# The two score matmuls of a biased key-tile pair issued together, ahead of the pair's four bias matmuls

## The chip, the cores and the metric

The kernel runs on the eight cores of one Trainium2 chip. Two cores share a batch; each takes every second token of it as its queries, and no core waits for another. The metric is the device time of the slowest core in microseconds (us), as a median over runs.

## What is computed

A transformer layer on x of shape 4 x 2048 x 256: layer norm, then attention with 16 heads of 16 channels, and beside it a feed-forward block with binarised weights.

```python
energy = jnp.einsum('bhqd,bhkd->bhqk', q, k)
rel = jnp.clip(pos[:, None] - pos[None, :] + (N - 1), 0, bias_table.shape[0] - 1)
energy = energy + bias_table[rel].transpose(2, 0, 1)[None]
att = jax.nn.softmax(energy / (scaling * temp), axis=-1)
out = jnp.einsum('bhqk,bhkd->bhqd', att, v)
...
x = x + attn(xn) + ffn(xn)
```

The position index is clipped to a table of 499 rows, so the bias varies over a narrow band of query and key positions only and is one constant elsewhere. The kernel subtracts that constant, and adds a bias only in the tiles that the band touches.

## The kernel before

Everything is written engine by engine, with semaphores by hand. Each core has 1024 queries. A *round* is one head and one chunk of 512 queries: 32 rounds, two for each head (`c = 0` and `c = 1`). `schedule()` makes one list of steps (`STEPS`) sorted by due time; every engine walks this same list in its order and does its own part of each step, so the order on each engine is fixed before the run.

In each round two things go on, for different rounds at the same time.

- **Maxima.** 16 units: TensorE multiplies 128 queries with 512 keys into one of three PSUM banks (`max_unit`, line 506), and VectorE reduces that bank to one maximum for each query (`reduce_unit`, line 925; line 922 where a bias is added first). TensorE may fill a bank again once the unit three places earlier is reduced (`max_slot`).
- **Exponentials.** One round later, 8 pairs of key tiles. `scores` (line 527) multiplies the keys of a tile with the 512 queries, one matmul for each tile of the pair. The operands have 50 rows (three parts of 16 channels and two rows that subtract the row's maximum). The first tile of a pair has its operands on partitions 0 to 49, the second on partitions 64 to 113, so the two use the two halves of the array's rows; the maxima's units alternate between the same halves (48 rows). A pair fills two neighbouring banks, and there are two such pairs of banks (`RING_BANKS`). ScalarE takes both banks in one exponential of 128 x 1024 (line 724); `times_v` (line 550) multiplies four exponentials with the values at a time, as matmuls that write 32 rows of one bank each.

The bias band touches the last two pairs of the rounds with `c == 0` (`near`). There each tile gets two more matmuls on its first 128 columns (the *narrow* pair) or its first 256 (the *wide* pair), line 534: `flip16` as weights, all 128 rows, and the high and low part of the bias as moving data, added into the tile's bank. Such a pair is two score matmuls and four bias matmuls; there are two such pairs for each head, 32 in all. ScalarE's exponential waits for the last matmul of a pair alone (`ring_ready`).

Between these, the list has other work for TensorE: the feed-forward's first layer (`hidden`, lines 589 and 590, into the score banks, taken by ScalarE's Gelu), which the due times put right ahead of the narrow pair of heads 3, 4, 7 and 8 (counted from 0); its second layer (`ffn_out`, lines 600 and 601, into a bank of the maxima), of which one step comes between the two pairs of head 5 and one between those of head 15; and the sums of the weighted values (`sum_att`, line 560). After head 14 no maxima are left, so the pairs of head 15 have no unit beside them.

Of the kernel before, what the change touches and what calls it, by code (L numbers as in the profile page):

```python
# [19 lines left out]
P = 128  # L20
# [15 lines left out]
OT = OWN // P  # L36
# [8 lines left out]
SLOTS = 3  # L45
# [18 lines left out]
TILES = QT  # L64
# [111 lines left out]
def build(nc, x, wq, bq, wk, bk, wv, bv, wp, bp, tab, temperature, w1t, b1, w2t, b2, out):  # L176
    with ExitStack() as ctx:
        def sb(name, shape, dt=F32):
            return ctx.enter_context(nc.sbuf_tensor(name, shape, dt))

        def sem(name):
            return ctx.enter_context(nc.semaphore(name))
# [7 lines left out]
        flip16 = sb("flip16", [P, P], F16)  # L190
# [55 lines left out]
        k_stack = sb("k_stack", [P, SLOTS, OWN], F16)  # L246
# [28 lines left out]
        ps = ctx.enter_context(nc.psum_tensor("ps", [P, 8, CHUNK], F32))  # L275
# [21 lines left out]
        bias16_loaded = [sem(f"bias16_loaded{s}") for s in range(2)]  # L297
        unit_ready, unit_done = sem("unit_ready"), sem("unit_done")
        peak_ok, peak_split = sem("peak_ok"), sem("peak_split")
        peak_loaded = [sem(f"peak_loaded{s}") for s in range(2)]  # L300
# [21 lines left out]
        def head_round(h):  # L322
            return h // QCHUNKS, h % QCHUNKS
# [115 lines left out]
        def _(pe):  # L439
# [70 lines left out]
            def ring_slot(place):  # L510

                if place < 2:
                    pe.wait_ge(prep_taken, PREP)
                at_least(pe, ring_taken, place - 1)
                return RING_BANKS[place % 2]

            def scores(place, tiles):

                bank = ring_slot(place)
                for b, tile in enumerate(tiles):  # L520
                    h, half, i = tile // TILES, tile % 2, (tile % TILES) // 2
                    n, c = head_round(h)
                    if tile % TILES == 0:
                        pe.wait_ge(peak_loaded[h % 2], 16 * 2 * (h // 2 + 1))
                    rows = slice(HALF * half, HALF * half + MROWS)
                    near = c == 0 and i >= OT - 2
                    last = pe.matmul(ps[:, bank + b, :], k_stack[rows, n % SLOTS, i * P:(i + 1) * P],  # L527
                                     q_stack[rows, n % SLOTS, c * CHUNK:(c + 1) * CHUNK], start=True, stop=not near)
                    if near:

                        pe.wait_ge(bias16_loaded[n % 2], 16 * (n // 2 + 1))
                        width = (i - (OT - 2) + 1) * P
                        for part in range(2):
                            last = pe.matmul(ps[:, bank + b, 0:width], flip16[:, :],  # L534
                                             bias_exp[:, n % 2, 2 * half + part, 2 * P - width:2 * P],
                                             start=False, stop=part == 1)
                last.then_inc(ring_ready, 1)
# [101 lines left out]
            for kind, args in STEPS:  # L639
                if kind == "max":  # L640
                    max_unit(*args)
                elif kind == "exp":
                    scores(*args)
                elif kind == "pv":
                    times_v(*args)
                elif kind == "sum":
                    sum_att(*args)
                elif kind == "turn":
                    turn_peak(*args)
                elif kind == "v":  # L650
                    values(*args)
                elif kind == "late":
                    late_qk(*args)
                elif kind == "alpha":
                    alphas(*args)
                elif kind == "hidden":
                    hidden(*args)
                elif kind == "y":
                    ffn_out(*args)
                elif kind == "o_turn":  # L660
                    turn_o(*args)
                elif kind == "project":
                    project_o(*args)
# [576 lines left out]
```

## Time and profile before

| | |
|---|---|
| median of 3 runs | 474.81 us (473.87 to 475.31) |
| profiled execution, slowest core (4): first to last instruction | 472.9 us |
| the other cores' spans in that execution | 468.9 to 472.4 us |
| TensorE matmul busy | 434.2 us (92%) |
| TensorE weight loads busy (beside matmuls) | 138.6 us (29%) |
| VectorE busy | 380.7 us (80%) |
| ScalarE busy | 352.6 us (75%) |
| GpSimd busy | 202.0 us (43%) |

The profile is one execution, from the first to the last instruction of a core. Its own time from outside is not listed; against the median of the runs 1.9 us lie around the span. Matmuls are pipelined, and each is listed from its start to a modelled end, so two that follow each other overlap in the list: what a matmul costs is read from the distance between starts. Busy shares are averages over the whole span.

### The profile page before, as it was taken

How to read it: one execution, taken by the hardware profiler on the slowest of the kernel's cores; microseconds unless marked ns; L12 is line 12 of the kernel's file. 1: busy time of each engine (PE TensorE's matmuls, PEld its weight loads, DVE VectorE, ACT ScalarE, POOL GpSimd, SP SyncE).
4: the chain of work that ended last, by engine and by line, in shares of the span. 5: the costliest groups of instructions: out<-in, count | busy, mean ns of one | idle time of the engine just before them, and what ended most of it. 6: DMA issues, size and time to landing. Idle time of an engine off the chain costs nothing.

```text
span 472.9 us, 8367 instructions; the slowest of 8 cores (468.9 to 472.9 us)
## 1 busy us (share of the span) xinstructions
PE 434.2 (92%) x2924; PEld 138.6 (29%) x2924; DVE 380.7 (80%) x818; ACT 352.6 (75%) x377; POOL 202.0 (43%) x288
## 2 busy tenths in 40 slices
PE   0387998999999999999999999999999999999996
PEld 0233642222223222253223222222222222223534
DVE  1976868999996987958996978999999999999123
ACT  3466667878788889846788889878878787878480
POOL 8148166222222594846222684852222222223252
PEclk9998998999999999999999999999999999999999
DMA  6913423231314122140313131232231413100002
GB/s 174 271 36 86 73 44 71 78 79 34 90 23 91 24 68 45 35 78 2 91 31 83 23 89 25 36 78 44 70 72 41 90 26 90 23 2 1 2 1 89
DMA packets 26777, 28.51 MB, mean 60 GB/s; under 512 B 5376, under 2 KB 19456, under 8 KB 26736
## 3 DMA queue, kind: packets, MB, share of 16 engines
q1 hardware_dynamic: 26736, 27.99, 26.7%
q8 instruction: 23, 0.38, 0.3%
q14 instruction: 18, 0.15, 0.1%
HBM read 20.36 MB, written 1.20 MB: 46 GB/s over the span
## 4 chain that ended last, share of the span: by engine, by line
PE 53%; DVE 38%; issue 4%; ACT 3%; DMA 2%; SPq 1%; ACTq 0%
DVE peaks L925 32%; PE ps L550 14%; PE ps L506 13%; PE ps L527 6%; PE ps L462 4%; PE ps L534 3%; PE ps L484 3%; PE ps L600 2%; DMA bqk_col<-in_bk 2%; PE ps L620 2%; PE ps L589 2%; PE ps L601 1%; PE ps L590 1%; ACT exps L724 1%; PE ps L560 1%
## 5 line engine op out<-in xcount | busy, mean ns | idle before, releaser
L724 ACT ACTIVATE exps<-ps,exp_scale 128x1024 f32<-128x1024 f32 x256 | 272.4, 1112 | 69.8 <-PE ps L527 47.9
L925 DVE TENSOR_REDUCE peaks<-ps 128x1 f32<-128x512 f32 x448 | 281.9, 680 | 23.1 <-PE ps L506 21.9
L506 PE MATMUL ps<-k_stack,q_stack 48*128 48x512 f16 x512 | 164.9, 386 | 6.6 <-DVE peaks L925 3.2
L527 PE MATMUL ps<-q_stack,k_stack 50*128 50x512 f16 x512 | 147.7, 382 | 2.0 <-ACT q_part L695 0.7
L550 PE MATMUL ps<-exps,v_ones 128*32 128x512 f32 x1024 | 136.4, 605 | 0.0
L1143 POOL TENSOR_SCALAR peak_rest<-peak 128x4 f32<-128x4 f32 x32 | 7.1, 222 | 205.0 <-DVE peak L930 205.0
L506 PEld LDWEIGHTS ps<-k_stack,q_stack 48*128 48x128 f16 x512 | 41.3, 93 | 170.9 <-DVE peaks L925 137.6
L922 DVE CUSTOM_DVE_ANT_0 ps<-ps,bias_max 128x512 f32<-128x512 f32 x64 | 43.5, 702 | 19.5 <-PE ps L506 19.5
L1117 POOL TENSOR_TENSOR early<-early 128x512 f16<-128x512 f32 x32 | 37.1, 1159 | 2.5
L1048 POOL TENSOR_TENSOR early<-early,zero_col 128x512 f16<-128x512 f32 x32 | 33.3, 1039 | 11.4 <-DVE x_in L949 7.7
L527 PEld LDWEIGHTS ps<-q_stack,k_stack 50*128 50x128 f16 x512 | 30.5, 94 | 17.3 <-ACT exps L724 6.3
L550 PEld LDWEIGHTS ps<-exps,v_ones 128*32 128x32 f32 x1024 | 20.1, 108 | 29.8 <-issue 29.8
L731 ACT ACTIVATE early<-ps 128x512 f32<-128x512 f32 x32 | 19.2, 600 | 3.5 <-PE ps L550 3.5
L534 PE MATMUL ps<-bias_exp,flip 128*128 128x128 f16 (+1 forms) x128 | 21.7, 251 | 0.0
L446 PE MATMUL ps<-ident,early 128*128 128x128 f32 x32 | 6.0, 351 | 14.8 <-ACT early L677 14.8
L1153 POOL TENSOR_TENSOR hid_parts<-early,hid_parts 128x512 f16<-128x512 f32 x16 | 18.5, 1155 | 1.3
L1098 POOL TENSOR_TENSOR k_part<-qk_val,k_part 128x512 f16<-128x512 f32 x8 | 9.7, 1217 | 19.2 <-DVE k_part L841 17.4
L1048 POOL TENSOR_TENSOR hid_parts<-early,zero_col 128x512 f16<-128x512 f32 x16 | 16.6, 1039 | 1.3
L1151 POOL TENSOR_TENSOR early<-early,hid_inverse 128x512 f32<-128x512 f32 x16 | 16.6, 1039 | 0.0
L560 PEld LDWEIGHTS ps<-fold,early 128*128 128x128 f16 x256 | 8.5, 96 | 26.1 <-DVE peaks L925 24.3
L600 PE MATMUL ps<-sign,hid_parts 128*128 128x256 bf16 x64 | 14.5, 273 | 0.7 <-issue 0.6
L601 PE MATMUL ps<-sign,hid_parts 128*128 128x256 bf16 x64 | 14.4, 273 | 0.0
(136 smaller groups left out, 389.1 us busy)
## 6 DMA issues: line engine op xcount, KB each, us to landing
bias_max<-bias_dram SPq DMA_DIRECT2D x16, 640.0 KB, 4.7
bias_exp<-bias_dram SPq DMA_DIRECT2D x16, 256.0 KB, 4.2
x_in<-in_x SPq DMA_DIRECT2D x4, 512.0 KB, 9.7
q_stack<-q_part SPq DMA_DIRECT2D x30, 64.0 KB, 2.3
k_stack<-k_part SPq DMA_DIRECT2D x30, 64.0 KB, 2.3
k_stack<-k_part SPq DMA_DIRECT2D x34, 32.0 KB, 2.0
q_stack<-q_part SPq DMA_DIRECT2D x34, 32.0 KB, 2.0
hid_parts<-in_w1t SPq DMA_DIRECT2D x1, 1024.0 KB, 7.0
```

Of the source, the lines that this page charges most:

```text
L506: pe.matmul(ps[:, max_slot(place), :], q_stack[rows, n % SLOTS, queries], k_stack[rows, n % SLOTS, pair * CHUNK:(pair + 1) * CHUNK], start ...
L527: last = pe.matmul(ps[:, bank + b, :], k_stack[rows, n % SLOTS, i * P:(i + 1) * P], q_stack[rows, n % SLOTS, c * CHUNK:(c + 1) * CHUNK], s ...
L534: last = pe.matmul(ps[:, bank + b, 0:width], flip16[:, :], bias_exp[:, n % 2, 2 * half + part, 2 * P - width:2 * P], start=False, stop=par ...
L550: last = pe.matmul(ps[g * VCOLS:(g + 1) * VCOLS, ATT_BANK, :], v_ones[:, key_tile, n, :], exps[:, tile % RING, :], start=quad == 0, stop=q ...
L600: pe.matmul(dst, hid_high[:, m, cols], sign2[:, m, :], start=m == 0, stop=False)
L601: last = pe.matmul(dst, hid_low[:, m, cols], sign2[:, m, :], start=False, stop=m == HT - 1)
L724: act.activation(exps[:, at:at + len(tiles), :], ps[:, bank:bank + len(tiles), :], ACT.Exp, scale=exp_scale[:, 0:1]).then_inc(ring_taken, 1)
L731: act.activation(att, ps[:, ATT_BANK, :], ACT.Copy).then_inc(att_copied, 1)
L922: dve.tensor_tensor_reduce(out=src, in0=src, in1=near, scale=1.0, scalar=-3.0e38, op0=ALU.add, op1=ALU.max, accum_out=into).then_inc(unit_ ...
L925: dve.tensor_reduce(into, src, AX.X, ALU.max).then_inc(unit_done, 1)
L1048: return pool.tensor_tensor(to, what, zero_col[:, 0:1].to_broadcast([P, what.shape[1]]), ALU.add)
L1117: pool.tensor_tensor(att_parts[:, 1, :], att, att_parts[:, 0, :], ALU.subtract).then_inc(att_split, 1)
```

## The change

In `scores`, a pair's two score matmuls are issued first, one after the other, and then, in the pairs with a bias, the four bias matmuls. Before, each tile's two bias matmuls came right behind its own score matmul. Number, shape, operands and banks of all matmuls stay as they are; the wait for the bias load is asked for once for a pair and stands behind both score matmuls.

```diff
             def scores(place, tiles):

                 bank = ring_slot(place)
-                for b, tile in enumerate(tiles):
-                    h, half, i = tile // TILES, tile % 2, (tile % TILES) // 2
-                    n, c = head_round(h)
-                    if tile % TILES == 0:
-                        pe.wait_ge(peak_loaded[h % 2], 16 * 2 * (h // 2 + 1))
+                h, i = tiles[0] // TILES, (tiles[0] % TILES) // 2
+                n, c = head_round(h)
+                if tiles[0] % TILES == 0:
+                    pe.wait_ge(peak_loaded[h % 2], 16 * 2 * (h // 2 + 1))
+                near = c == 0 and i >= OT - 2
+                for half in range(2):
                     rows = slice(HALF * half, HALF * half + MROWS)
-                    near = c == 0 and i >= OT - 2
-                    last = pe.matmul(ps[:, bank + b, :], k_stack[rows, n % SLOTS, i * P:(i + 1) * P],
+                    last = pe.matmul(ps[:, bank + half, :], k_stack[rows, n % SLOTS, i * P:(i + 1) * P],
                                      q_stack[rows, n % SLOTS, c * CHUNK:(c + 1) * CHUNK], start=True, stop=not near)
-                    if near:
-
-                        pe.wait_ge(bias16_loaded[n % 2], 16 * (n // 2 + 1))
-                        width = (i - (OT - 2) + 1) * P
+                if near:
+
+                    pe.wait_ge(bias16_loaded[n % 2], 16 * (n // 2 + 1))
+                    width = (i - (OT - 2) + 1) * P
+                    for half in range(2):
                         for part in range(2):
-                            last = pe.matmul(ps[:, bank + b, 0:width], flip16[:, :],
+                            last = pe.matmul(ps[:, bank + half, 0:width], flip16[:, :],
                                              bias_exp[:, n % 2, 2 * half + part, 2 * P - width:2 * P],
                                              start=False, stop=part == 1)
                 last.then_inc(ring_ready, 1)
```

TensorE's order at the narrow and the wide pair of a head, with the maxima's units (line 506) between them, before:

```order
L506 MATMUL ps<-k_stack,q_stack 128x512
L527 MATMUL ps<-q_stack,k_stack 128x512
L534 MATMUL ps<-bias_exp,flip 128x128 x2
L527 MATMUL ps<-q_stack,k_stack 128x512
L534 MATMUL ps<-bias_exp,flip 128x128 x2
L506 MATMUL ps<-k_stack,q_stack 128x512 x2
L527 MATMUL ps<-q_stack,k_stack 128x512
L534 MATMUL ps<-bias_exp,flip 128x256 x2
L527 MATMUL ps<-q_stack,k_stack 128x512
L534 MATMUL ps<-bias_exp,flip 128x256 x2
L506 MATMUL ps<-k_stack,q_stack 128x512
L550 MATMUL ps<-exps,v_ones 32x512 x4
```

TensorE at the same place of the changed kernel, whose lines below the edit are one higher:

```order
L506 MATMUL ps<-k_stack,q_stack 128x512
L527 MATMUL ps<-q_stack,k_stack 128x512 x2
L535 MATMUL ps<-bias_exp,flip 128x128 x4
L506 MATMUL ps<-k_stack,q_stack 128x512 x2
L527 MATMUL ps<-q_stack,k_stack 128x512 x2
L535 MATMUL ps<-bias_exp,flip 128x256 x4
L506 MATMUL ps<-k_stack,q_stack 128x512
L551 MATMUL ps<-exps,v_ones 32x512 x4
```

In each pair the second score matmul moved ahead of the first tile's two bias matmuls; nothing else moved. The instructions of VectorE, ScalarE, GpSimd and the DMA queue are the same in the same order.

## Rows read from the trace of the kernel before

**Rows 1.** The page, its first line.

```profile
span 472.9 us, 8367 instructions; the slowest of 8 cores (468.9 to 472.9 us)
```

**Rows 2.** Windows: length; PE, PEld, DVE, ACT, POOL busy us (count); clock; DMA share; GB/s.

```profile
355.90:373.90 18.00, 17.55 (x130) 4.25 (x124) 17.76 (x35) 15.35 (x16) 6.17 (x12) 1.00 0.21 38
351.60:355.90 4.30, 4.30 (x32) 1.31 (x30) 3.35 (x9) 2.52 (x3) 0.00 (x0) 1.00 0.67 151
```

**Rows 3.** Timeline, TensorE, head 11: start us, us from first start to last end.

```profile
351.67 0.39 PE L506 MATMUL ps<-k_stack,q_stack 48*128 48x512 f16 x1
351.68 0.39 PE L527 MATMUL ps<-q_stack,k_stack 50*128 50x512 f16 x1
352.00 0.29 PE L534 MATMUL ps<-bias_exp,flip 128*128 128x128 f16 x2
352.21 0.39 PE L527 MATMUL ps<-q_stack,k_stack 50*128 50x512 f16 x1
...
352.75 0.39 PE L506 MATMUL ps<-k_stack,q_stack 48*128 48x512 f16 x2
352.98 0.38 PE L527 MATMUL ps<-q_stack,k_stack 50*128 50x512 f16 x1
353.29 0.39 PE L534 MATMUL ps<-bias_exp,flip 128*128 128x256 f16 x2
...
354.25 0.39 PE L506 MATMUL ps<-k_stack,q_stack 48*128 48x512 f16 x1
```

**Rows 4.** Timeline, VectorE, head 11; in brackets the idle time before, and its releaser.

```profile
353.18 0.70 DVE L922 CUSTOM_DVE_ANT_0 ps<-ps,bias_max 128x512 f32<-128x512 f32 x1 [0.32 <-PE ps L506]
...
355.99 1.89 DVE L925 TENSOR_REDUCE peaks<-ps 128x1 f32<-128x512 f32 x3 [0.62 <-PE ps L506]
```

**Rows 5.** Groups by line and shape, TensorE: busy us, mean ns of one.

```profile
L534 PE MATMUL ps<-bias_exp,flip 128*128 128x256 f16 x64 | 12.6, 278 | 0.0
...
L534 PE MATMUL ps<-bias_exp,flip 128*128 128x128 f16 x64 | 9.1, 224 | 0.0
```

**Rows 6.** Timeline, TensorE, head 3: a score pair without bias.

```profile
157.12 0.39 PE L527 MATMUL ps<-q_stack,k_stack 50*128 50x512 f16 x2
157.46 0.39 PE L506 MATMUL ps<-k_stack,q_stack 48*128 48x512 f16 x1
```

**Rows 7.** Timeline, TensorE: first and last of eight matmuls of one `hidden` step.

```profile
150.25 0.38 PE L589 MATMUL ps<-xt_high,sign 128*128 128x512 f16 x1
...
151.76 0.38 PE L590 MATMUL ps<-xt_low,sign 128*128 128x512 f16 x1
```

**Rows 8.** Timeline, TensorE's weight loads, one `sum_att`.

```profile
358.05 0.27 PEld L560 LDWEIGHTS ps<-fold,early 128*128 128x128 f16 x8 [0.84 <-DVE peaks L925]
```

**Rows 9.** Timeline, head 3: ScalarE, and the wide pair's first score matmul.

```profile
152.18 1.45 ACT L760 ACTIVATE early<-ps,b_col,gelu_scale 128x512 f32<-128x512 f32 x2 [0.28 <-PE ps L590]
153.65 1.28 ACT L724 ACT_TABLE_LOAD   x1
154.94 4.13 ACT L724 ACTIVATE exps<-ps,exp_scale 128x1024 f32<-128x1024 f32 x4
...
153.68 0.39 PE L527 MATMUL ps<-q_stack,k_stack 50*128 50x512 f16 x1
```

**Rows 10.** Timeline, TensorE, head 5: start of the second-layer step.

```profile
203.38 0.27 PE L600 MATMUL ps<-sign,hid_parts 128*128 128x256 bf16 x1 [0.63 <-issue]
```

**Rows 11.** Timeline, TensorE, head 15: both pairs and what follows each.

```profile
444.75 0.39 PE L527 MATMUL ps<-q_stack,k_stack 50*128 50x512 f16 x1
...
445.73 0.27 PE L600 MATMUL ps<-sign,hid_parts 128*128 128x256 bf16 x1
...
447.57 0.39 PE L527 MATMUL ps<-q_stack,k_stack 50*128 50x512 f16 x1
...
448.86 1.06 PE L550 MATMUL ps<-exps,v_ones 128*32 128x512 f32 x8
```

**Rows 12.** Windows, as in the second group: the first half of the program.

```profile
70.00:80.00 10.00, 8.16 (x39) 2.14 (x37) 7.86 (x20) 8.16 (x10) 6.33 (x7) 0.83 0.40 91
```

## The prediction

> **What bounds the kernel now.** I read the averages last. The span of the profiled execution is 472.9 us [rows 1], and in it no engine is full. So I took the windows first, for one head in the steady part: 18.0 us outside the biased pairs, and the 4.3 us from the unit beside the narrow pair until VectorE has its next input [rows 2]. Outside, VectorE is busy 17.76 of 18.00 us. Its reductions run end to end, and TensorE, though "busy" 17.55, is the one that waits for a bank here and there. In the stretch with the biased pairs it is the other way round: VectorE is busy 3.35 of 4.30 us and waits 0.32 us and then 0.62 us, both times for a unit of line 506 [rows 4]. That unit is late because TensorE, which works in order, has the biased pairs ahead of it. So a microsecond saved on TensorE is worth something in this stretch only, and there it is worth a full microsecond as long as VectorE still has idle time to give: 4.30 - 3.35 = 0.95 us for each head. All the steps behind are counted from VectorE's reductions or from TensorE's matmuls, and move with them.
>
> The timeline of TensorE in this stretch then tells what a pair costs, by the distance between starts. Narrow pair: the unit's matmul starts at 351.67 with the first score matmul beside it (351.68), the next units at 352.75: 1.08 us. Wide pair: from its first score matmul at 352.98 to the next unit at 354.25: 1.27 us [rows 3]. The pieces:
> - From a score matmul (half of the rows) to a bias matmul (all rows): 0.32 us (351.68 to 352.00), 0.31 in the wide pair (352.98 to 353.29).
> - From one bias matmul to the next: the two together last 0.29 us, one 0.22 on 128 columns, so they start 0.07 apart; on 256 columns 0.39 less 0.28, so 0.11 [rows 3, 5]. I take 0.12 there, since 1.27 comes out with it.
> - From the second bias matmul back to one on half the rows: 352.21 - 352.00 - 0.07 = 0.14 to 0.15 us, and 0.20 in the wide pair (1.27 less 0.31, 0.12, 0.32 and 0.12 leaves 0.40 for the two ways back).
> - Two matmuls on the same half: 352.75 to 352.98, 0.22 to 0.23 us apart. On different halves they start together: the unit at 351.67 and the score matmul at 351.68, or the two units at 352.75, listed as two that last 0.39 together [rows 3].
>
> So of 1.08 us the two changes from half rows to all rows take 0.64, and of 1.27 us 0.63; a score matmul in its proper place takes almost nothing.
>
> **The change part by part.** Nothing is added or removed; 32 pairs, two for each of 16 heads, have one change to all rows and one change back fewer, and one more step from bias to bias.
>
> *Score matmul next to score matmul.* In the wide pair both halves are free at the same time, as the two units ahead of it started together, so the two score matmuls start together. A score pair without bias does just that elsewhere: two in 0.39 us [rows 6]. In the narrow pair the unit holds the second tile's half, so the second score matmul starts 0.22 us behind the first.
>
> *Four bias matmuls in a row.* The second and the third now go to different banks. The first layer's step shows what that costs: eight full-row matmuls with a bank change after the fourth start at 150.25 and last at 151.76 [rows 7], seven steps of 0.216 us, so the change of bank costs nothing that shows. I take 0.07 and 0.12 for all three steps. The upper bound is a step like the one from half rows to all rows, 0.32 us, at the bank change.
>
> Here a page speaks against me. The eight weight loads of `sum_att`, of the full 128 x 128 array, are all done in 0.27 us from first start to last end [rows 8], so loads follow each other by less than 0.04 us. The Trainium skill's "TensorE: Matmul & The Clock Gate", section "LDWEIGHTS (loading the stationary operand)", puts a load at its columns over 1.2 GHz, so 107 ns for 128, and bias matmuls that each load their own weights could not start 0.07 us apart; the trace disagrees. By that rule a narrow pair's three steps take 0.32 us and not 0.21, and the sum below would be 6.6 us in place of 7.8 (468.2).
>
> *Narrow pair:* 0.22 + 0.32 + 3 x 0.07 + 0.15 = 0.90 in place of 1.08, 0.18 us saved. *Wide pair:* 0.31 + 3 x 0.12 + 0.20 = 0.87 in place of 1.27, 0.40 us saved. Together 0.58 us a head, less than the 0.95 us that VectorE has idle there, so VectorE takes all of it: of its wait of 0.32 us some 0.14 is left, and of the 0.62 about 0.4 (part of it is used up earlier, where VectorE now runs end to end across the stretch's middle). ScalarE's exponentials become ready earlier by the same 0.18 and 0.58, and the score banks come free earlier.
>
> *The bias wait* is passed once instead of twice, behind both score matmuls. No row shows TensorE waiting for this load; what would be queued behind it is the rest of the pair as before. Nothing.
>
> By heads:
> - **Ten plain heads** (0, 1, 2, 6 and 9 to 14), with the steps of rows 3: 10 x 0.58 = 5.8 us.
> - **Heads 3, 4, 7 and 8**, behind a first-layer step. ScalarE's Gelus last until 152.18 + 1.45 = 153.63, and the wide pair's first score matmul waits for their banks until 153.68 [rows 9]. The narrow pair's 0.18 goes into that wait. The wide pair's 0.40 reaches VectorE at its next 0.62 us wait, but ScalarE, after loading the table of the exponential (1.28 us), runs four exponentials without a gap from 154.94 on, which can't come earlier. The second ends at about 157.05, and the score pair at 157.12 waits for its banks [rows 6, 9]; it stays where it is, and the unit behind it, which can follow by 0.22, comes at 157.34 in place of 157.46, 0.12 earlier. So between 0.12 and 0.40 us reach the rest, by how much slack VectorE has when that unit arrives. I take the middle, 0.25: 4 x 0.25 = 1.0 us.
> - **Head 5.** The second-layer step between its two pairs starts at 203.38 after TensorE was idle 0.63 us [rows 10]: it needs GpSimd's split of the hidden values, so the narrow pair's 0.18 is lost. The wide pair has one unit beside it as the narrow ones have: 0.22 + 0.32 + 0.36 + 0.20 = 1.10 against 1.28: 0.2 us.
> - **Head 15**, where no units are left and VectorE has little to do: narrow pair 445.73 - 444.75 = 0.98, wide pair 448.86 - 447.57 = 1.29 [rows 11]. With both score matmuls together, 0.32 + 0.21 + 0.06 = 0.59 and 0.32 + 0.36 + 0.20 = 0.88: 0.4 each, 0.8 us, all on TensorE's path to the end.
>
> Sum: 5.8 + 1.0 + 0.2 + 0.8 = 7.8 us. The span goes from 472.9 to 465.1, and the median, 1.9 us above it, from 474.8 to **467.0 us**. The sum's own bounds: if heads 3, 4, 7 and 8 kept all 0.58 and head 5 both its savings, 9.3 us (465.5).
>
> **The rivals.**
> *A. The score matmuls do not run side by side* in the wide pairs, but 0.22 us apart as in the narrow ones. Against it: [rows 6], and units of both halves that start together [rows 3]. For it: no row shows two units and then two score matmuls back to back. It takes 0.22 off each of ten plain heads (2.2), 0.22 off both pairs of head 15 (0.4) and some 0.1 off heads 3, 4, 7 and 8, which keep little anyway (0.4); head 5 is counted so already. 7.8 - 3.0 = 4.8 us are left: 470.0 us.
>
> *B. Four bias matmuls in a row do not keep 0.07 us.* At the upper bound, 0.32 at the change of bank, a narrow pair loses 0.25 and a wide one 0.20: a plain head keeps 0.13, heads 3, 4, 7 and 8 some 0.15, head 15 0.35, together about 2.2 us: 472.6. If only the weights' change sets the step, and it is never under the 0.12 us of the wide pairs [rows 3], a narrow pair loses 3 x 0.05; with ten plain heads and head 15 that is 1.7 us: 468.7. [Rows 7] speak against the first form, [rows 8] against the second; the second is the mechanism of the page's rule above.
>
> *C. TensorE is not the bound, and nothing changes:* 474.8. It would be so if VectorE took the same time for a head whatever TensorE does; the 0.32 and 0.62 us in [rows 4] speak against it. The Trainium skill's "Perfetto Trace Analysis", section "Identifying the Most-Contended Engine", has TensorE judged by its weight loads' busy share and not by its matmuls', and the fullest engine optimized first; that would be VectorE here, and the change does not touch it. Over the whole span the trace agrees with that order; in this stretch it does not.
>
> *D. Slower.* Each engine's order is fixed and every step comes no later than before, so the time can rise only if instructions last longer. The one such effect that the trace shows is TensorE's granted clock: 0.83 on average from 70 to 80 us [rows 12], so about a third of those 10 us at the lower level, 1.2 GHz. Half speed for 3.4 us costs at most 1.7 us. If the clock fell so again in stretches with biased pairs, now that TensorE is done with them sooner, then from six times on (6 x 1.7 is more than 7.8 + 1.4) the kernel would be slower; with eight, 474.8 - 7.8 + 13.6 = 480.6 us. Against it: the biased stretch and the one behind it are at 1.00 [rows 2], and in both TensorE is listed as busy almost throughout.
>
> **How the numbers follow.** Forecast (a saving of 6.0 to 9.3 us) 0.77; A 0.09; B 0.07; C 0.04; D 0.03. Within 0.3% (1.4 us) is about what a measurement of this kernel can't tell from no change, by the 1.4 us between its runs. C gives no change, and the first form of B, at 2.2 us, comes near that border; so faster 0.92, same 0.05, slower 0.03. The forecast's own range is 465.5 less half a microsecond of scatter, to 474.8 - 6.0 plus the same: 465.0 to 469.3. A at 470.0 lies above it, so the range is 465.0 to 470.3, which leaves out C, D, the first form of B and tails, under 2 in 10.
>
> **What would show it.** In the changed trace: in a narrow pair score matmuls 0.22 us apart, then four bias matmuls 0.07 apart, and 0.90 us from unit to unit; in a wide pair two score matmuls that start together, and 0.87 us to the next unit. VectorE's waits there at about 0.14 and 0.4 us. In heads 3, 4, 7 and 8 the exponentials behind the table load at the same distance from it as now; in head 5 a longer idle time ahead of line 601 (600 before). The distance between plain heads' stretches shorter by 0.58 us. Score matmuls 0.22 apart in wide pairs would mean A, bias matmuls further apart B, unchanged VectorE waits C. The forecast is wrong if the pairs get shorter as worked out and VectorE's or ScalarE's waits turn up elsewhere in the round, on something that I took to move along.

## The result: 467.28 us in place of 475.06

The changed kernel's median is 467.28 us (466.04 to 467.88, four runs) against 475.06 (473.87 to 476.08, four runs) of the kernel before in the same comparison: ratio 0.9832, 95% interval 0.9809 to 0.9855, a gain of 6.9 to 9.1 us. A second comparison gave 0.9827 (0.9812 to 0.9841). The ratios, here and below, leave out a few disturbed runs; the medians do not. The profiled execution took 467.0 us; its page, as [rows 1]:

```profile
span 464.9 us, 8367 instructions; the slowest of 8 cores (461.7 to 464.9 us)
PE 421.3 (91%) x2924; PEld 136.6 (29%) x2924; DVE 379.9 (82%) x818; ACT 352.5 (76%) x377; POOL 202.0 (43%) x288
```

The work is the same and the span is 8.0 us shorter. The two windows that answer to [rows 2], the stretch with the biased pairs first (length; busy us of PE, PEld, DVE, ACT, POOL; clock; DMA share; GB/s):

```profile
346.90:350.60 3.70, 3.70 (x32) 1.22 (x30) 3.24 (x9) 2.53 (x3) 0.00 (x0) 1.00 0.68 154
350.60:368.60 18.00, 17.56 (x130) 4.26 (x124) 17.76 (x35) 15.35 (x16) 6.17 (x12) 1.00 0.22 43
```

Outside the biased stretch nothing moved: VectorE is busy 17.76 of 18.00 us, as before. Inside, 4.30 us became 3.70, and VectorE's idle time fell from 0.95 to 0.46 us. TensorE's timeline there, which answers to [rows 3]:

```profile
347.01 0.39 PE L506 MATMUL ps<-k_stack,q_stack 48*128 48x512 f16 x1
347.01 0.60 PE L527 MATMUL ps<-q_stack,k_stack 50*128 50x512 f16 x2
347.54 0.40 PE L535 MATMUL ps<-bias_exp,flip 128*128 128x128 f16 x4
347.87 0.39 PE L506 MATMUL ps<-k_stack,q_stack 48*128 48x512 f16 x2
348.10 0.38 PE L527 MATMUL ps<-q_stack,k_stack 50*128 50x512 f16 x2
348.41 0.61 PE L535 MATMUL ps<-bias_exp,flip 128*128 128x256 f16 x4
348.96 0.39 PE L506 MATMUL ps<-k_stack,q_stack 48*128 48x512 f16 x1
349.27 0.64 PE L551 MATMUL ps<-exps,v_ones 128*32 128x512 f32 x4
```

The narrow pair takes 0.86 us from unit to unit (347.01 to 347.87) instead of 1.08, the wide pair 0.86 from its first score matmul to the next unit (348.10 to 348.96) instead of 1.27. The two score matmuls of the wide pair start together: they last 0.38 us together, as one does (row 348.10). The kernel before reached the values (line 550) 2.89 us after the first score matmul at 351.68, the changed one after 2.26:

```profile
354.57 0.64 PE L550 MATMUL ps<-exps,v_ones 128*32 128x512 f32 x4
```

So 0.63 us is taken off this stretch. VectorE got all of it. Its reductions in the changed kernel, which answer to [rows 4]:

```profile
348.05 0.14 DVE L923 DVE_READ_ACCUMULATOR2_ANT peaks<- 128x1 f32 x1
348.30 0.70 DVE L923 CUSTOM_DVE_ANT_0 ps<-ps,bias_max 128x512 f32<-128x512 f32 x1
...
348.91 0.73 DVE L923 CUSTOM_DVE_ANT_0 ps<-ps,bias_max 128x512 f32<-128x512 f32 x1
...
349.56 0.69 DVE L926 TENSOR_REDUCE peaks<-ps 128x1 f32<-128x512 f32 x1
350.70 0.69 DVE L926 TENSOR_REDUCE peaks<-ps 128x1 f32<-128x512 f32 x1 [0.45 <-PE ps L506]
```

and the middle of the same piece before:

```profile
353.79 0.73 DVE L922 CUSTOM_DVE_ANT_0 ps<-ps,bias_max 128x512 f32<-128x512 f32 x1
...
354.68 0.69 DVE L925 TENSOR_REDUCE peaks<-ps 128x1 f32<-128x512 f32 x1
```

The first wait fell from 0.32 us to 0.11 (348.05 + 0.14 to 348.30), 0.21 less. From the last reduction with a bias to the first without, 0.89 us (353.79 to 354.68) became 0.65 (348.91 to 349.56), 0.24 less. The last wait fell from 0.62 to 0.45, 0.17 less. Together 0.62 us.

**Where the 8 us come from.** The work between two heads repeats, so the cleanest measure is a distance inside one trace: from the first score matmul of a head's narrow pair to that of the next head; for head 15, to VectorE's last sum. (From that sum's start to the end of the span it is 3.2 to 4.2 us on the cores of the executions of this study, and head 0's pair comes between 77 and 84 us; both scatter, whatever the kernel. The distance between them does not: it is 388.3 to 388.4 us on all eight cores before, and 379.9 to 380.0 after.)

| per head, us | before | after | change | forecast |
|---|---|---|---|---|
| each of ten plain heads (head 11: 351.68 to 374.20, 347.01 to 368.90) | 22.52 | 21.89 | -0.63 | -0.58 |
| each of heads 3, 4, 7, 8 (head 3: 152.08 to 178.47, 150.49 to 176.63) | 26.39 | 26.14 | -0.25 | -0.25 |
| head 5 | | | -0.21 | -0.2 |
| head 15 to VectorE's last sum (444.75 to 469.73, 437.56 to 461.70) | 24.98 | 24.14 | -0.84 | -0.8 |
| head 0 to the last sum | 388.3 | 380.0 | -8.3 | -7.8 |

### The profile page after: what moved, and what is told of

Same layout as the page of the kernel before. It is cut to its first block, busy times and chain, and to the rows that moved or that the text cites. A ratio compares the mean times of both kernels' runs of the same rounds, so it can differ in the third digit from the quotient of the medians.

```text
span 464.9 us, 8367 instructions; the slowest of 8 cores (461.7 to 464.9 us)
## 1 busy us (share of the span) xinstructions
PE 421.3 (91%) x2924; PEld 136.6 (29%) x2924; DVE 379.9 (82%) x818; ACT 352.5 (76%) x377; POOL 202.0 (43%) x288
## 4 chain that ended last, share of the span: by engine, by line
PE 51%; DVE 36%; ACT 5%; issue 4%; DMA 2%; SPq 1%; ACTq 0%
DVE peaks L926 30%; PE ps L551 14%; PE ps L506 13%; PE ps L527 5%; PE ps L462 4%; ACT exps L725 3%; PE ps L484 3%; PE ps L535 2%; DMA bqk_col<-in_bk 2%; PE ps L601 2%; PE ps L621 2%; PE ps L590 2%; PE ps L602 2%; PE ps L591 1%; PE ps L561 1%
## 5 line engine op out<-in xcount | busy, mean ns | idle before, releaser
L527 PE MATMUL ps<-q_stack,k_stack 50*128 50x512 f16 x512 | 137.9, 381 | 4.5 <-ACT exps L725 2.3
L527 PEld LDWEIGHTS ps<-q_stack,k_stack 50*128 50x128 f16 x512 | 27.7, 94 | 15.3 <-ACT exps L725 8.5
L535 PE MATMUL ps<-bias_exp,flip 128*128 128x128 f16 (+1 forms) x128 | 16.1, 248 | 0.0
```

The lines of the kernel that those rows point to most:

```text
L527: last = pe.matmul(ps[:, bank + half, :], k_stack[rows, n % SLOTS, i * P:(i + 1) * P], q_stack[rows, n % SLOTS, c * CHUNK:(c + 1) * CHUNK] ...
L535: last = pe.matmul(ps[:, bank + half, 0:width], flip16[:, :], bias_exp[:, n % 2, 2 * half + part, 2 * P - width:2 * P], start=False, stop= ...
```

## The experiments

All kernels ran on one chip beside the kernel before, in two sets: e1 to e4, and the changed kernel again with e5 to e7. The table has the ratio of the times to the kernel before in the same set, and the distances above in the trace of each kernel's slowest core (plain head is head 11, whole is head 0 to the last sum, gain is the whole against before; the distances of the changed kernel are those of the section above). In some of them lines stand a few numbers higher.

| kernel | median us | ratio (95%) | plain head | head 3 | head 15 | whole | gain |
|---|---|---|---|---|---|---|---|
| before | 474.1 / 474.8 | | 22.52 | 26.39 | 24.98 | 388.3 | |
| after again | 466.91 | 0.9827 (0.9812-0.9841) | 21.89 | 26.14 | 24.14 | 380.0 | 8.3 |
| e1: narrow pairs alone | 472.97 | 0.9964 (0.9945-0.9982) | 22.30 | 26.39 | 24.55 | 385.8 | 2.6 |
| e2: wide pairs alone | 469.59 | 0.9886 (0.9846-0.9926) | 22.09 | 26.13 | 24.56 | 382.5 | 5.9 |
| e3: other order of banks | 466.50 | 0.9819 (0.9787-0.9851) | 21.88 | 26.14 | 24.14 | 380.0 | 8.3 |
| e4: bias blocks apart | 472.43 | 0.9949 (0.9929-0.9969) | 22.41 | 26.13 | 24.13 | 385.3 | 3.0 |
| e5: wide bias behind the unit | 464.84 | 0.9791 (0.9775-0.9808) | 21.78 | 26.13 | 24.13 | 378.6 | 9.7 |
| e6: before, no table loads | 473.80 | 0.9992 (0.9977-1.0007) | 22.52 | 26.39 | 24.98 | 388.4 | 0.0 |
| e7: after, no table loads | 464.80 | 0.9782 (0.9761-0.9803) | 21.88 | 25.97 | 24.13 | 379.3 | 9.0 |

**Half of the change at a time.** `bias(half)` is the wait and one tile's two bias matmuls; e2 has `OT - 1`.

```diff
+                together = i == OT - 2
                 for half in range(2):
...
-                if near:
...
+                    if near and not together:
+                        last = bias(half)
+                if near and together:
                     for half in range(2):
-                        for part in range(2):
...
+                        last = bias(half)
```

> Only the narrow pair of each head is issued in the new order; the wide pair stays as before. Theory (each change of TensorE from matmuls on half of the rows to matmuls on all rows and back costs 0.3 and 0.15 to 0.2 us, and the new order has one fewer in each pair): a narrow pair takes 0.87 us from unit to unit in place of 1.08, so ten plain heads save 0.21 each and head 15 saves 0.42; heads 3, 4, 7, 8 and 5 lose it in a wait. Together 2.5 us: 475.06 to 472.5. Rival (the gain is the two score matmuls running side by side): in the narrow pair the second one runs 0.22 us behind the first, so only head 15 gains, 0.4 us: 474.6.

> Only the wide pair of each head is issued in the new order; the narrow pair stays as before. Theory: 0.42 us in each of ten plain heads, 0.24 in heads 3, 4, 7 and 8, 0.2 in head 5 and 0.42 in head 15, together 5.8 us: 469.3; with the narrow pairs' 2.5 it adds up to the 8.3 us by which the stretches of the whole change got shorter. Rival (VectorE's idle time there is used up by the first saving that comes): each half alone gives nearly the whole, 7 us or more, and the two halves add up to much more than the whole.

Narrow pairs alone take 0.22 us off a plain head and nothing off head 3; wide pairs alone 0.43 and 0.26. The two gains, 2.6 and 5.9, make up the whole, 8.3, to 0.2 us. In head 15 the narrow pair alone is worth 0.43 us, twice the 0.22 of a plain head; there no unit holds a half, and its two score matmuls start together (the changed kernel's row at 437.56 below). That the narrow pair's saving is worth nothing in heads 3, 4, 7 and 8, as the prediction had it, is shown by e1 itself.

**Does the change of bank cost anything?** The four bias matmuls in the order that changes the bank at every step, instead of once.

```diff
-                    for half in range(2):
-                        for part in range(2):
+                    for part in range(2):
+                        for half in range(2):
```

> The changed kernel with its four bias matmuls taken in turns between the two banks (first tile, second tile, first, second), so three changes of bank in a row of four in place of one. Theory: a change of bank costs TensorE nothing, the four start 0.06 (narrow) and 0.11 us (wide) apart as in the changed kernel, and the time is that of the changed kernel, 467.3. Rival (a change of bank within full-row matmuls costs a step like that from half rows to all rows, 0.3 us): two more such steps of 0.2 to 0.25 us in each pair, which takes back most of the gain: 472 or more.

The two groups of four in head 11 of e3:

```profile
347.65 0.40 PE L535 MATMUL ps<-bias_exp,flip 128*128 128x128 f16 x4
...
348.52 0.61 PE L535 MATMUL ps<-bias_exp,flip 128*128 128x256 f16 x4
```

Four take 0.40 and 0.61 us, to the hundredth what they take in the changed kernel. A change of bank between full-row matmuls costs nothing here.

**Is it the score matmuls side by side, or the bias matmuls in one block?** In e4 the score matmuls stay adjacent, but the second tile's bias matmuls go behind the next unit, where a unit follows the pair.

```diff
                 elif kind == "exp":
-                    scores(*args)
+                    pair = scores(*args)
...
+                        bias(0)
+                        if before_unit:
+                            waiting.append((bias, 1))
+                        else:
+                            bias(1)
```

> The two score matmuls stay together, but the next unit of the maxima, on half of the rows, is put between the first tile's bias matmuls and the second tile's (where no unit follows, in head 15, the four stay together). So the score matmuls run side by side as in the changed kernel, and the number of changes between half rows and all rows is that of before. Theory (these changes are the price): plain heads are back at about their old length, 22.40 us from one to the next in place of 22.51 before and 21.88 changed; about 2.8 us in all: 472.3. Rival (the gain is the score matmuls side by side): plain heads stay at 21.9 us and the time at about 467.5.

Head 11 of e4, TensorE:

```profile
349.46 0.29 PE L539 MATMUL ps<-bias_exp,flip 128*128 128x128 f16 x2
349.68 0.39 PE L508 MATMUL ps<-k_stack,q_stack 48*128 48x512 f16 x1
350.00 0.28 PE L539 MATMUL ps<-bias_exp,flip 128*128 128x128 f16 x2
350.22 0.39 PE L508 MATMUL ps<-k_stack,q_stack 48*128 48x512 f16 x1
350.22 0.60 PE L529 MATMUL ps<-q_stack,k_stack 50*128 50x512 f16 x2
```

From the bias matmuls to a unit it is 0.22 us, and from the unit back to bias matmuls 0.32 again (349.68 to 350.00): a second change to all rows is paid, and a plain head keeps 0.11 us of the 0.63. Heads 3 and 15 keep their gain. The loss of 0.52 us has two parts, though. In e4 the unit ahead holds one half, so the score matmuls of its wide pair are 0.22 us apart (they last 0.60 us together and not 0.38); that part is not from the bias block. The other 0.30 is from the changes of rows. So both count: matmuls on the same rows in one block, and score matmuls that run side by side.

The Trainium skill's "TensorEngine Tiling (Array Packing)", section "Key Properties", says that a change of tiling mode drains TensorE. The trace fits that: a bias matmul comes 0.31 to 0.32 us behind a matmul on half the rows, where a second one on the same half comes 0.22 us behind it.

**Can the remaining wait of VectorE be used?** It still waits 0.45 us, for the first unit behind the values that follow the wide pair (line 506 at 350.27 in the changed kernel). In e5 the unit between the wide pair and the values goes ahead of the pair's four bias matmuls, which stay in one block, so that the values and that later unit come earlier.

```diff
+                            if before_unit and i == OT - 1:
+                                waiting.append((bias, half))
+                            else:
+                                bias(half)
```

> The changed kernel with the unit that follows the wide pair put ahead of the wide pair's four bias matmuls, so that TensorE goes from the bias matmuls straight to the matmuls with the values. Theory (TensorE's changes of kind of matmul are the price of the stretch, and VectorE still waits there): the unit no longer costs a change back and another one; from the unit beside the narrow pair to the values 2.16 us in place of 2.27, so 0.10 us for each of eleven heads and about 1.2 us in all: 466.1; the distance from one plain head to the next 21.78 in place of 21.88. Rival (VectorE, which gets that unit 0.6 us earlier but no unit after it any sooner, is now the bound): no change, 467.3.

> The changed kernel once more, to have it on the same chip and in the same rounds as the three others of this call: 467.3, 0.983 of before.

The last four steps of TensorE in head 11 of e5:

```profile
345.06 0.38 PE L529 MATMUL ps<-q_stack,k_stack 50*128 50x512 f16 x2
345.27 0.38 PE L508 MATMUL ps<-k_stack,q_stack 48*128 48x512 f16 x1
345.58 0.61 PE L539 MATMUL ps<-bias_exp,flip 128*128 128x256 f16 x4
346.12 0.64 PE L558 MATMUL ps<-exps,v_ones 128*32 128x512 f32 x4
```

and VectorE's reduction behind it:

```profile
347.55 0.69 DVE L945 TENSOR_REDUCE peaks<-ps 128x1 f32<-128x512 f32 x1 [0.34 <-PE ps L508]
```

The wait is 0.34 us in place of 0.45, a plain head 21.78 in place of 21.89, and the whole 1.4 us shorter by the trace. Ten plain heads give 1.0 us of it, and head 5, 0.51 us shorter than before in place of 0.21, another 0.3, where 0.10 had been expected. By the ratios e5 (0.9775 to 0.9808) is faster than the changed kernel (0.9812 to 0.9841), so the rival is out. The medians differ by 2.1 us, more than the traces; what makes up the rest is not shown.

**What holds heads 3, 4, 7 and 8 back?** They keep 0.25 us where a plain head keeps 0.63. My theory was the table load ahead of the exponentials. In e6 (on the kernel before) and e7 (on the changed one) the Gelus are replaced by a function that shares a table with the exponential. The values of the feed-forward block differ, the amount of work does not: these 16 activations take 0.77 us each in e6 as in the kernel before.

```diff
-                    last = act.activation(hid[:, m % (HT // 2), :], ps[:, RING_BANKS[place % 2] + b, :], ACT.Gelu,
+                    last = act.activation(hid[:, m % (HT // 2), :], ps[:, RING_BANKS[place % 2] + b, :], ACT.Identity,
```

> The kernel before, with ScalarE's Gelu replaced by Identity with the same scale and bias, so that the loads of ScalarE's table around the Gelus disappear (8 of 10) and the feed-forward's values are others. To be read against the next kernel. Theory: faster than before, as ScalarE reaches the biased pairs of heads 3, 4, 7 and 8 over 1 us sooner each; the size of this alone settles nothing.

> The changed kernel, with the Gelu replaced by Identity in the same way. Theory (in heads 3, 4, 7 and 8 the table load behind the Gelus keeps ScalarE, and with it the score banks, from moving up, and so cuts the wide pair's saving from 0.42 to 0.24 us): without the load these heads are shorter than those of the kernel before without the load by 0.42 us or a little less, and the two kernels are 0.5 to 0.7 us further apart than the two with the load, 8.8 us in place of 8.2. Rival (the rest of the saving is lost elsewhere, on GpSimd's or VectorE's side): these heads differ by 0.24 us as before, and the two kernels by 8.2.

The first expectation missed in its sign: without the load the kernel before is not faster (0.9977 to 1.0007), although head 3's exponentials now start 0.16 us ahead of the wide pair's first score matmul and not 1.26 us behind it (153.68 and 154.94 in [rows 9]). ScalarE and TensorE in head 3 of e6:

```profile
152.41 1.11 ACT L724 ACTIVATE exps<-ps,exp_scale 128x1024 f32<-128x1024 f32 x1
153.97 1.11 ACT L724 ACTIVATE exps<-ps,exp_scale 128x1024 f32<-128x1024 f32 x1 [0.44 <-PE ps L534]
...
152.57 0.39 PE L527 MATMUL ps<-q_stack,k_stack 50*128 50x512 f16 x1
...
156.35 0.39 PE L506 MATMUL ps<-k_stack,q_stack 48*128 48x512 f16 x1
```

The unit at 156.35 still follows 3.78 us behind the wide pair's first score matmul, as before (153.68 to 157.46, [rows 6, 9]). The whole is the same to 0.1 us. So in the kernel before, the table load lay hidden under TensorE's and VectorE's work. In the changed kernel it does not. Head 3 there, TensorE and ScalarE, which answer to [rows 6, 9]:

```profile
152.10 0.39 PE L527 MATMUL ps<-q_stack,k_stack 50*128 50x512 f16 x2 [0.35 <-ACT early L761]
...
155.53 0.39 PE L527 MATMUL ps<-q_stack,k_stack 50*128 50x512 f16 x2 [0.40 <-ACT exps L725]
155.76 0.38 PE L506 MATMUL ps<-k_stack,q_stack 48*128 48x512 f16 x1
...
152.06 1.28 ACT L725 ACT_TABLE_LOAD   x1
153.36 4.13 ACT L725 ACTIVATE exps<-ps,exp_scale 128x1024 f32<-128x1024 f32 x4
```

The unit comes 3.66 us behind the wide pair's first score matmul (152.10 to 155.76), 0.12 less than before, because the score pair ahead of it waits 0.40 us for an exponential that the table load has pushed back. In e7, without the load, both fall away:

```profile
148.75 0.39 PE L527 MATMUL ps<-q_stack,k_stack 50*128 50x512 f16 x2 [0.35 <-ACT early L761]
...
151.38 0.59 PE L527 MATMUL ps<-q_stack,k_stack 50*128 50x512 f16 x2
...
152.10 0.39 PE L506 MATMUL ps<-k_stack,q_stack 48*128 48x512 f16 x1
```

Now it is 3.35 us (148.75 to 152.10), 0.43 less than in e6, and head 3 is 0.42 us shorter than in e6 (26.39 to 25.97): the wide pair's whole saving. The narrow pair's is still lost, in the wait for the activations of line 761, which stays at 0.35 us. The two kernels without table loads are 9.1 us apart by their traces, against 8.3 with them, and 9.0 by their medians, against 7.9. This fits the theory and not its rival.

## Why the prediction was right, and the term that was mis-sized

**The bound.** VectorE waits for TensorE in the biased stretch only, and a plain head gets shorter by what TensorE saves there: the stretch shrank by 0.63 us and so did the head, while the window outside kept its 17.76 of 18.00 us. This rules out rival C, by which the waits would have stood. The Trainium skill's "Perfetto Trace Analysis", section "Identifying the Most-Contended Engine", has the fullest engine optimized first; over the whole span that would be VectorE. In this stretch the trace disagrees: the 0.63 us came off TensorE's work.

**The pairs.** The mis-sized term is the step from one bias matmul to the next. I took 0.07 us in the narrow pair and 0.12 in the wide one for all three steps. The groups of the changed kernel (busy us, mean ns of one), as [rows 5]:

```profile
L535 PE MATMUL ps<-bias_exp,flip 128*128 128x256 f16 x64 | 9.8, 275 | 0.0
...
L535 PE MATMUL ps<-bias_exp,flip 128*128 128x128 f16 x64 | 6.4, 222 | 0.0
```

Four narrow ones last 0.40 us together and one 0.22, so three steps take 0.18: 0.06 each. Four wide ones give (0.61 - 0.28) / 3 = 0.11. By the single starts in the trace, the first step behind a score pair takes 0.067 us (0.120 in the wide pair) and each of the other two 0.055 (0.109). The kernel before has only first steps, so 0.07 and 0.12 were right readings that did not hold for the rest of a longer block. The narrow pair came to 0.86 us, not 0.90, and the wide one to 0.86, not 0.87. That is 0.05 us a plain head and 0.5 us over ten, which is the whole difference between the 7.8 us of the sum and the 8.3 of the traces. The medians gained 7.8 us all the same (475.06 to 467.28). That they meet the forecast to 0.3 us is luck: the interval is 6.9 to 9.1, and the meeting proves no term.

Steps of 0.06 us in the narrow pair, in e3 with a change of bank at each, rule out both forms of rival B. The Trainium skill's "TensorE: Matmul & The Clock Gate", section "LDWEIGHTS (loading the stationary operand)", puts a load of 128 columns at 107 ns; by an estimate from that, bias matmuls with a load each could not follow closer. The trace disagrees, with 0.06 us a step.

**Score matmuls side by side.** Rival A is out: in the wide pair the two start together at 348.10. They are 0.22 us apart where a unit holds a half (the narrow pair here, both pairs in e4). This is worth more than the prediction's list of pieces lets one see. It put the whole 0.32 us from a score matmul to a bias matmul down to the change of rows, and called a score matmul in its proper place almost free. But 0.22 of the 0.32 is what a matmul on the same half would also wait, so the change itself adds 0.10, and the way back about as much (0.15 and 0.20 us against steps of 0.06 and 0.11). Of a wide pair's 0.42 us about half is the change saved, and half the second score matmul beside the first. The narrow pair of a plain head has the first half alone, 0.22; that of head 15 has both.

**Heads 3, 4, 7 and 8.** The unit comes 0.12 us earlier, as worked out. One part was placed wrongly: VectorE gets ahead not at the wait of 0.62 us, which stands, but at the two before it (0.32 and 0.41 us before, 0.11 and 0.20 after). The 0.25 was the middle between 0.12 and 0.40, a choice and not a working; the trace says what decided it. TensorE's sums of the values and VectorE in head 3, in the changed kernel:

```profile
157.06 0.36 PE L561 MATMUL ps<-fold,early 128*128 128x32 f16 x8
...
156.71 0.68 DVE L926 TENSOR_REDUCE peaks<-ps 128x1 f32<-128x512 f32 x1
157.47 0.18 DVE L948 RECIPROCAL rden<-ps 128x4 f32<-128x4 f32 x1
```

and before:

```profile
158.77 0.37 PE L560 MATMUL ps<-fold,early 128*128 128x32 f16 x8
...
158.72 0.68 DVE L925 TENSOR_REDUCE peaks<-ps 128x1 f32<-128x512 f32 x1
159.31 0.17 DVE L947 RECIPROCAL rden<-ps 128x4 f32<-128x4 f32 x1
```

The reciprocal needs these sums, and TensorE, in its order, comes to them only behind the score pair that waits. They end at 157.42, just ahead of the reciprocal; before, they had been done 0.17 us when VectorE came to it. It starts 0.76 us after the reduction ahead of it, where it took 0.59. So VectorE takes the wide pair's saving and gives back 0.17 of it: 0.42 - 0.17 = 0.25. e7, in which it gives nothing back (26.39 to 25.97), confirms the cause.

**Head 5.** The narrow pair's saving turned into idle time ahead of the second layer's step, 0.84 us against 0.63 in [rows 10]. The bracket below names VectorE, but the step starts 0.10 us behind the end of GpSimd's last split (201.21), as it did before (203.28), which fits the reason that the prediction gave. The wide pair's next unit follows the first score matmul by 1.07 us instead of 1.28:

```profile
201.31 0.27 PE L601 MATMUL ps<-sign,hid_parts 128*128 128x256 bf16 x1 [0.84 <-DVE peaks L923]
...
203.15 0.60 PE L527 MATMUL ps<-q_stack,k_stack 50*128 50x512 f16 x2
...
204.22 0.39 PE L506 MATMUL ps<-k_stack,q_stack 48*128 48x512 f16 x1
```

**Head 15.** The pairs that answer to [rows 11] take 0.56 and 0.86 us, where I worked out 0.59 and 0.88 and before they took 0.98 and 1.29; all of it reaches VectorE's last sum (0.84 us).

```profile
437.56 0.39 PE L527 MATMUL ps<-q_stack,k_stack 50*128 50x512 f16 x2
...
438.12 0.27 PE L601 MATMUL ps<-sign,hid_parts 128*128 128x256 bf16 x1
...
439.96 0.39 PE L527 MATMUL ps<-q_stack,k_stack 50*128 50x512 f16 x2
...
440.82 1.06 PE L551 MATMUL ps<-exps,v_ones 128*32 128x512 f32 x8
```

**The clock.** Rival D did not come: the granted clock is 1.00 in both windows of head 11 after the change, and over the whole span 0.993 to 0.996 on the eight cores, against 0.992 to 1.000 before.

## What to carry to other kernels

Order TensorE's work so that matmuls on the same rows of the array stand in one block, and put matmuls on different halves next to each other. Here a change from half the rows to all of them adds 0.10 us and the way back about as much, a score matmul beside one on the other half saves 0.22, and the order of banks changes nothing. Price such a saving in the stretch where the other engine waits, head by head, and for each neighbour ask what becomes the next limit: a table load that was free before the change took 0.17 us from each of four heads after it. When a small term is off, distances inside one trace show it, where the medians of a few runs scatter by more than the term.

## What the hardware showed that I had not expected

- Full-row matmuls of 128 columns with a weight load each start 0.06 us apart, with or without a change of bank (four in 0.40 us); those of 256 columns 0.11.
- A table load of 1.28 us on ScalarE cost nothing in the kernel before (ratio 0.9992 without eight of ten loads), and 0.17 us a head as soon as TensorE reached the next score pair earlier.
